# The experts' gated product moved from VectorE to ScalarE and GpSimd, with the rounds written out

**Profile.** How to read it: one execution, slowest core, us unless ns; L and a number is a source line. 1 busy time by engine, 2 the same in 40 slices (tenths; PEclk the granted TensorE clock), 3 DMA queues, 4 the chain that set the end, 5 groups by cost and what they waited for, 6 DMA issues and landing times.

```text
span 2415.2 us, 48685 instructions
## 1 busy us (share of the span) xinstructions
PE 2089.1 (86%) x15472; PEld 1731.8 (72%) x15472; DVE 1984.6 (82%) x6288; ACT 1437.0 (59%) x3750; POOL 470.3 (19%) x778
## 2 busy tenths in 40 slices
PE   3579999988999888988998989998889989988886
PEld 2457777777777777777777777777777777777765
DVE  3338898888889888888988878988888888888876
ACT  4446666666666666665666656666666656666432
POOL 1111222211222211122222112221112222121200
PEclk7669999999999999999999989999999999999898
DMA  5000000000000000000000000000000000000000
GB/s 146 3 3 1 6 6 6 6 7 1 6 6 6 7 6 3 4 6 7 6 6 6 1 7 6 6 6 7 6 1 6 6 7 6 6 6 1 4 3 5
DMA packets 28329, 20.32 MB, mean 8 GB/s; under 512 B 3570, under 2 KB 26676, under 8 KB 27796
## 3 DMA queue, kind: packets, MB, share of 16 engines
q1 hardware_dynamic: 26722, 16.27, 2.4%
q10 hardware_dynamic: 1330, 0.64, 0.1%
HBM read 12.71 MB, written 4.19 MB: 7 GB/s over the span
## 4 chain that ended last, share of the span: by engine, by line
PE 57%; DVE 24%; issue 10%; ACT 7%; DVEq 1%; POOL 1%; ACTq 0%; DMA 0%; POOLq 0%
PE pick L786 20%; PE mid L786 10%; PE c_ps L786 8%; PE b_ps L786 5%; PE mid_acc L786 5%; DVE dots L1351 4%; PE b_ps L791 3%; DVE state L1062 3%; PE mid L791 3%; DVE hot_lo L1321 2%; PE pick_sum L786 2%; DVE pick L1339 2%; DVE hot_hi L1321 2%; ACT L750 2%; DVE top_two L1115 1%
## 5 line engine op out<-in xcount | busy, mean ns | idle before, releaser
L1062 DVE TENSOR_TENSOR_SCAN state<-dA,b_ps 128x512 f32<-128x512 f32 x256 | 310.8, 1214 | 97.6 <-PE b_ps L791 88.6
L558 POOL TENSOR_TENSOR y_pair<-y_pair,state_c 128x512 f32<-128x512 f32 x192 | 244.0, 1271 | 524.7 <-DVE state_c L1073 524.7
L626 ACT ACTIVATE dBu_t<-du_t,b_tok 128x128 f32<-128x128 f32 x1024 | 321.3, 392 | 7.4 <-PE b_ps L791 7.3
L743 ACT ACTIVATE dots<-pick 128x512 f32<-128x512 f32 x256 | 152.9, 597 | 217.0 <-PE pick L786 217.0
L786 PE MATMUL mid<-moe_gu,x_t 128*128 128x256 f32 x1024 | 264.0, 387 | 0.0
L786 PE MATMUL pick_sum<-w_up,dots 128*128 128x128 f32 x2048 | 255.1, 276 | 0.0
L786 PE MATMUL pick<-x_t,w_down 128*128 128x256 f32 x1024 | 242.9, 385 | 0.0
L786 PEld LDWEIGHTS pick_sum<-w_up,dots 128*128 128x128 f32 x2048 | 241.8, 192 | 0.1
L1351 DVE TENSOR_TENSOR dots<-pick,dots 128x512 f32<-128x512 f32 x256 | 167.6, 681 | 86.9 <-PE pick L786 85.8
L786 PEld LDWEIGHTS mid<-moe_gu,x_t 128*128 128x128 f32 x1024 | 186.4, 195 | 34.0 <-issue 13.7
L786 PEld LDWEIGHTS pick<-x_t,w_down 128*128 128x128 f32 x1024 | 181.5, 190 | 34.8 <-ACT dots L743 7.6
(11 more groups left out here) (212 smaller groups left out, 4419.3 us busy)
## 6 DMA issues: line engine op xcount, KB each, us to landing
x_in<-in_x SPq DMA_DIRECT2D x32, 128.0 KB, 2.2
out<-x SPq DMA_DIRECT2D x32, 128.0 KB, 1.8
w_down<-in_down_t SPq DMA_DIRECT2D x1, 1024.0 KB, 7.4
hot_lo<-in_expert_lo SPq DMA_DIRECT2D x1, 1024.0 KB, 7.6
moe_gu<-in_moe_Wg SPq DMA_DIRECT2D x1, 512.0 KB, 5.0
moe_gu<-in_moe_Wu SPq DMA_DIRECT2D x1, 512.0 KB, 5.9
moe_d<-in_moe_Wd SPq DMA_DIRECT2D x1, 512.0 KB, 7.3
hot_hi<-in_expert_hi SPq DMA_DIRECT2D x1, 512.0 KB, 8.2
```

What stands on the lines that cost most here:

```text
L558: pool.tensor_tensor(y_pair[:], y_pair[:], state_c[:, c % RING], ALU.add)\
L626: last = act.activation(dBu_t[:, c % 2, n, h], du_t[:, h], ACT.Copy, scale=b_tok[:, h, 2 * c + n:2 * c + n + 1])
L743: act.activation(dots[:, 2 * c:2 * c + 2], pick_ps[c % 2][:].rearrange("p (a t) -> p a t", a=2), ACT.Silu).then_inc(dots_ready.sem, 1)
L1062: vec.tensor_tensor_scan(state[:], dA[:, 2 * c:2 * c + 2].rearrange("p n t -> p (n t)"), b_ps[:], 0.0, ALU.mult, ALU.add).then_inc(scanned ...
```

**Old kernel.**

| | before |
|---|---|
| median of 3 runs | 2425.27 us (2415.44 to 2431.64) |
| the profiled execution's own time | 2416.98 us |
| its span in the profile | 2415.2 us |
| mean granted TensorE clock, share of full | 0.943 |
| PE busy | 2089.1 us, 86% |
| DVE busy | 1984.6 us, 82% |
| ACT busy | 1437.0 us, 59% |
| POOL busy | 470.3 us, 19% |
| chain that ended last | PE 57%, DVE 24%, issue 10%, ACT 7%, POOL 1% |

**Reference program.**

```python
weights = _routing_weights(x, Wr, temperature)
gate = jnp.einsum('btd,edi->beti', x, Wg)
up = jnp.einsum('btd,edi->beti', x, Wu)
h = jax.nn.silu(gate) * up
e_out = jnp.einsum('beti,eid->betd', h, Wd)
out = jnp.einsum('bte,betd->btd', weights, e_out)
```

**Change tried.** VectorE's two instructions for an expert go. In their place ScalarE, behind the silu, copies up out of PSUM in two instructions, each scaled by the expert's weight of the token, into a new SBUF tile `e_up`; GpSimd multiplies `e_silu` by `e_up` in one instruction for both halves. For expert 0 ScalarE waits for the weights ahead of its copies. The loop over four rounds is written out, so that all waits are on constants. The picks go ahead of the mixer in VectorE's order, and most of the tables of slots have other places, some of them shown here. The mixer's own operations are the same.

```diff
-DVE_ORDER = ("mixer", "picks", "middle")
+DVE_ORDER = ("picks", "mixer", "middle")
...
-SCAN = (15, 19, 22, 27, 29, 33, 35, 37)
-TURN = (15, 17, 19, 24, 28, 32, 35, 36)
-FEED = (8, 11, 18, 24, 25, 27, 33, 34)
+SCAN = (16, 19, 24, 28, 30, 35, 37, 38)
+TURN = (16, 18, 20, 25, 28, 31, 35, 36)
+FEED = (11, 11, 18, 24, 25, 25, 33, 34)
...
-EXPERT_IN = (2, 3, 8, 10, 14, 14, 19, 24)
-EXPERT_ACT = (3, 3, 9, 10, 16, 16, 21, 25)
-EXPERT_MUL = (4, 5, 10, 13, 17, 17, 22, 24)
-EXPERT_TURN = (6, 6, 10, 13, 17, 19, 25, 29)
-EXPERT_OUT = (10, 11, 13, 17, 20, 24, 28, 31)
+EXPERT_IN = (3, 3, 8, 10, 14, 14, 19, 24)
+EXPERT_ACT = (3, 4, 9, 9, 15, 15, 20, 23)
+EXPERT_MUL = (4, 5, 10, 12, 15, 16, 19, 23)
+EXPERT_TURN = (7, 7, 10, 13, 17, 18, 26, 27)
+EXPERT_OUT = (12, 13, 16, 18, 23, 28, 31, 31)
...
-def run_and_drain(engine, steps, NB):
-
-
-    times = (NB - FIRST_ROUND - 1) // UNROLL
-    with engine.Fori(1, 1 + times * UNROLL, step=UNROLL) as i:
-        for n in range(UNROLL):
-            weave(steps, i + n)
-    for i in range(1 + times * UNROLL, NB):
+def run_and_drain(steps, NB):
+
+
+    for i in range(1, NB):
         weave(steps, i, NB)
...
+                for e in due(EXPERT_MUL, slot):
+                    pool.wait_ge(e_silu_ready.sem, e_silu_ready.at(b, e + 1))
+                    pool.wait_ge(e_up_ready.sem, e_up_ready.at(b, e + 1))
+
+                    pool.wait_ge(e_turned.sem, e_turned.at(b, max(e - 1, 0)))
+                    pool.tensor_tensor(e_w[:, e % 2], e_silu[:, e % 2], e_up[:, e % 2], ALU.mult).then_inc(e_w_ready.sem, 1)
...
                     act.activation(e_silu[:, e % 2], mid_tiles[e % 2][:, :, 0], ACT.Silu).then_inc(e_silu_ready.sem, 1)
+                    if e == 0:
+                        act.wait_ge(weights_ready.sem, weights_ready.at(b))
+                    for h in range(H):
+                        last = act.activation(e_up[:, e % 2, h], mid_tiles[e % 2][:, h, 1], ACT.Copy,
+                                              scale=w_tok[:, h, e:e + 1])
+                    last.then_inc(e_up_ready.sem, 1)
...
-                for e in due(EXPERT_MUL, slot):
-                    vec.wait_ge(e_silu_ready.sem, e_silu_ready.at(b, e + 1))
-
-                    vec.wait_ge(e_turned.sem, e_turned.at(b, max(e - 1, 0)))
-                    if e == 0:
-                        vec.wait_ge(weights_ready.sem, weights_ready.at(b))
-                    for h in range(H):
-                        last = vec.scalar_tensor_tensor(e_w[:, e % 2, h], e_silu[:, e % 2, h], w_tok[:, h, e:e + 1],
-                                                        mid_tiles[e % 2][:, h, 1], ALU.mult, ALU.mult)
-                    last.then_inc(e_w_ready.sem, 1)
-                    yield
```

More of the change, by code:

```diff
@@ L46 @@
 ACT_ORDER = ("picks", "mixer", "middle")
-DVE_ORDER = ("mixer", "picks", "middle")
-CONV = 0
+DVE_ORDER = ("picks", "mixer", "middle")
+CONV = 3
 PROJ = 4
@@ L59 @@
 MIX_NORM = 43
-LOGITS = 1
+LOGITS = 2
 DISTANCES = 3
@@ L64 @@
 WEIGHTS = 4
-EXPERT_IN = (2, 3, 8, 10, 14, 14, 19, 24)
-EXPERT_ACT = (3, 3, 9, 10, 16, 16, 21, 25)
-EXPERT_MUL = (4, 5, 10, 13, 17, 17, 22, 24)
-EXPERT_TURN = (6, 6, 10, 13, 17, 19, 25, 29)
-EXPERT_OUT = (10, 11, 13, 17, 20, 24, 28, 31)
-MOE_VAR = 33
-MOE_NORM = 37
+EXPERT_IN = (3, 3, 8, 10, 14, 14, 19, 24)
[3 more added lines that the diff above has]
+EXPERT_OUT = (12, 13, 16, 18, 23, 28, 31, 31)
+MOE_VAR = 32
+MOE_NORM = 36
 X2_TURN = 37
@@ L75 @@
 PROBS = 43
[L76 to L82, removed]
-PAIRS = 9
[L84 to L98, removed]
+ATTEND = 42
+ATTN_VAR = 45
+ATTN_NORM = 46
+SIM = (3, 3, 3, 4)
+KEYS_TOP = (6, 6)
+KEYS_NAME = (6, 8)
+PAIRS = 9
+NAME_EXPERTS = 12
+TO_SLOTS = 15
+DOTS = (4, 4, 4, 6, 8, 9, 10, 10)
+MLP_IN = (11, 12, 18, 20)
+MLP_MUL = (11, 15, 20, 20)
+HOT = (16, 27)
+PICKED = (16, 28)
+SPREAD = (22, 22, 22, 22, 28, 30, 32, 32)
+COEF = (22, 24, 24, 27, 29, 29, 33, 34)
+SUM_START = (23, 32)
+SUM_EXPERTS = (23, 25, 27, 27, 34, 36, 36, 40)
+PICKS_VAR = 42
+PICKS_NORM = 45
 E_RING = 4
@@ L306, in build @@
         e_silu = sb("e_silu", [2, H, P])
+        e_up = sb("e_up", [2, H, P])
         e_w = sb("e_w", [2, H, P])
@@ L421, in build @@
         e_silu_ready = signal("e_silu_ready", EXPERTS)
+        e_up_ready = signal("e_up_ready", EXPERTS)
         e_w_ready = signal("e_w_ready", EXPERTS)
@@ L601, in _ @@
             fill(steps, NB)
-            run_and_drain(pool, steps, NB)
+            run_and_drain(steps, NB)
         @block.scalar
@@ L779, in _ @@
             fill(steps, NB)
-            run_and_drain(act, steps, NB)
+            run_and_drain(steps, NB)
         @block.tensor
@@ L1017, in _ @@
             fill(steps, NB)
-            run_and_drain(pe, steps, NB)
+            run_and_drain(steps, NB)
         @block.vector
@@ L1413, in _ @@
             fill(steps, NB)
-            run_and_drain(vec, steps, NB)
+            run_and_drain(steps, NB)
 def kernel(**inputs):
```

**After the run.** New time over old: 1.0081, so slower.

The changed kernel took 2447.43 us in the median of five runs (2442.99 to 2448.27), the kernel before 2428.58 us beside it (2415.44 to 2433.01). The ratio is 1.0081, with a 95% interval of 1.005 to 1.0113: slower by 0.8%. The profiled execution of the changed kernel took 2447.43 us itself, with a span of 2445.5 us.

What follows compares the result with a forecast made beforehand. TensorE and VectorE, each in a fixed order, were taken to bound it together; gains of 2.4 and 0.6 us less 0.8 us gave about 2.2 us a round, some 70 us over 32 rounds: 2355 us, range 2250 to 2440 us.

Steps and rivals of the forecast that it cites:

- Half of VectorE's freed time: The change takes 4.7 us a round off VectorE; half of it, 2.4 us, was counted as a shorter round.
- Room on ScalarE and GpSimd: Scaled copies add 5.0 us a round to ScalarE, products 5.2 us to GpSimd; neither was to fill its engine.
- Expert 0, 0.8 us lost a round: On the chain, two copies and a GpSimd product, 1.3 us, replace 0.61 us, with one more hand-over: about 0.8 us lost.
- Waits on constants: With the loop of rounds written out, waits on constants may save some issue time, an estimated 0.6 us a round.
- the sum: All gains and losses together: about 2.2 us a round gained, some 70 us over 32 rounds.
- The case on the other side: Longer hand-over at three or four experts, or ScalarE awaiting weights: 3 us a round lost, about 2470 us; slower, 0.20.

**Why the prediction was wrong.**

The prediction was 2355 us, with a range of 2250 to 2440 us and 0.63 on faster; the kernel took 2447.43 us, 0.8% slower than before.

**The main cause.** TensorE waits longer for the experts' product, which now goes from VectorE's weights over ScalarE to GpSimd before TensorE can transpose it. With the product moved alone, slots and loop as before, the kernel took 2508.97 us against 2423.23 us, and TensorE's wait for the product rose from 29.3 to 113.7 us: 86 us of time, 84 us of wait. With the rounds written out, the same move costs 115 us (2492.44 against 2377.6 us). In the change two things hide most of it: the written-out rounds, which alone gain 46 us, and the new slots, which win 45 us back for the moved product (2492.44 to 2447.43 us). What is left, -46 + 115 - 45 = +24 us by medians, is the slowdown, 19 us as measured between the two kernels directly. The first two terms hang on their order: with the product moved first, it costs 86 us, and writing the rounds out then gains only 17 us (2508.97 to 2492.44 us).

**Half of VectorE's freed time, 2.4 us a round: this is the step that failed.** The prediction took 150.2 us off VectorE, and counted half of it as a shorter round, because VectorE and TensorE were nearly equally busy (62 us of its round against 63.4, which it gave as 64). VectorE's busy time did fall, by 134 us, but its wait for TensorE ahead of the mixer's scan rose from 88.6 to 187.5 us. Seven of the eight experts, which were to bring the gain, brought a loss: with only experts 1 to 7 moved, in the slots of before and with the rounds written out, a full-clock round was 71.11 us against 68.70 us with none moved. Their products had been taken to lie where TensorE works without a gap, and so to be free to come later. The first was so, the second was not: in a full-clock round with all eight moved, rounds written out and slots as before, TensorE waited 1.37, 0.36, 0.74 and 0.95 us for four of them, 3.4 us together, where it had waited 0.6 us for one. How much VectorE's time is worth without a longer way for the product wasn't measured.

**Room on ScalarE and GpSimd.** The sizes were near: 159.9 us of copies against 161 expected, and 0.73 us for a product against 0.65. The conclusion that both engines have room was true of their busy time and missed their order. With all eight products moved in the slots of before, a GpSimd sum of 1.27 us that stood ahead in its queue held one product back by 0.97 us, though GpSimd was busy for a quarter of the span.

**Expert 0, 0.8 us lost a round.** The size was right for a round at full clock: the time from the weights to the first transposes of the product grew from 0.98 to 1.75 us, and with expert 0 alone back on VectorE the full-clock round fell from 70.80 to 70.07 us. (The 0.61 us that the prediction set against it are the two instructions of the next expert, which are as long as expert 0's.) The price was double, 51 us for the kernel (2395.95 against 2447.43 us) and not 26, because TensorE's wait for that product is 1.82 us long, and behind it the granted clock fell to half for some us in 15 of 28 rounds. With the wait at 1.05 us, only one of 28 rounds had a fall. The prediction had no term for the clock, though the round of 71.1 us that it reckoned with has such a fall in it; an ordinary round of the kernel before was 69.31 us.

**Waits on constants, 0.6 us a round.** With only the rounds written out, an ordinary full-clock round fell from 69.31 to 68.70 us, as much as the term; that the constants did it isn't shown. What the sum lacked is the loop's turn: in the kernel before TensorE stood idle for about 2.2 us behind the loop's branch, six times, 13.4 us in all, and with the rounds written out that is gone. So the mean round fell by 1.07 us, and the whole gain was 46 us.

**The case on the other side.** The prediction named the longer hand-over at three or four of the experts as the strongest way to a loss, and had 0.20 on slower by over 1%. The mechanism is what happened: in the new slots TensorE waits for three products in a round (1.82, 0.36 and 0.25 us). The time itself lies in the band within 1%, which had 0.17. That its 2470 us lie near the measured time is luck, since the hand-over cost 86 to 115 us and two gains of about 45 us each hid most of that; and 2470 us follow from 3 us lost against half of the 3.0 us of gains, while half of the 2.2 us of the sum would give 2486 us.

**What stays open.** What the new slots would do by themselves isn't known: with all products back on VectorE in the new slots the kernel took 2440.85 us, but there VectorE waited 2.30 us for a silu ahead of the mixer's work, since the slots were laid for a product elsewhere. What makes the engines stand idle behind the loop's branch wasn't followed up, nor why the clock falls behind the same wait in some rounds and not in others.

**What to carry to other kernels.**

Taking work off a busy engine is worth something only if the result doesn't reach the next engine later: before counting the freed time, add up the way of each result over all engines that it now passes, with what stands ahead of it in each one's order, and compare it with the slack to its reader. An operation right behind a late input (here expert 0 behind the weights) is the last one to give to a longer way; leaving that one on VectorE was worth 51 us. When a change carries several edits, each may be large and of opposite sign: here 0.8% was the remainder of -46, +115 and -45 us, and the first two change with the order in which the edits are made.

**What the runs showed of the hardware.**

- A wait of TensorE of about 1.8 us in a round of 71 us matters beyond its length. Behind it TensorE's granted clock fell from full to half for some us in 15 of 28 rounds, and a round with such a fall was 1.5 to 1.8 us longer (72.26 against 70.80 us; 71.12 against 69.31 us before). With no steady wait over 1.1 us, in the kernel with expert 0 back on VectorE, one of 28 rounds had a fall. The length of a wait alone doesn't settle it: with all products back on VectorE in the new slots TensorE waited 2.2 us in every round, and 6 of 28 had a fall.
- Writing out a loop of four rounds, the same tensor instructions in the same order, took 1.9% off a kernel whose engines wait on one another all the time: the chain's issue time went from 10% to 5%, and the mean round from 70.75 to 69.68 us. Nearly half of that was TensorE standing idle at each of six turns of the loop, for 1.95 to 2.42 us; no such stretch is left with the rounds written out.
